# Slots' branch first, time mix six steps behind, both outputs summed in one accumulator

### Which function is being tuned?

```python
# time mix (xt = layernorm(x) of the branch's input, x_prev = xt shifted by one)
K = (xt*mk + x_prev*(1-mk)) @ Wk.T;  V = (... mv ...) @ Wv.T;  R = sigmoid((... mr ...) @ Wr.T)
S_t = S_{t-1} * decay + K_t
y = (R * ((S*first + K) * V)) @ Wo.T
# slots
h = gelu(ctx @ w1 + b1);  logits = (h @ w2 + b2) / (|tau| + 0.1)
alpha = softmax over the 8 largest of 64, zero elsewhere
si = (alpha.T @ x) / alpha.sum(tokens)
S_new = GRU(si, slot_init);  y = layernorm(S_new + attention(S_new)) * ln_g + ln_b
out = (alpha @ (y @ wvp + bvp)) @ wo + bo
```

### What does the change do?

The slots' branch of each group (turn, hidden layer, logits, best eight) is no longer issued beside the time mix of the group: the time mix runs six steps behind, so that groups 0 to 2 are issued in the loop and groups 3 to 7 between the steps of the slots' update. GpSimd's adds of the normed input to ACC and the first five fills of x_sorted come ahead of the first difference. rw has a buffer for each group; y is no longer added on its own: the Wo product and the slots' product of a group are summed in PSUM and added to ACC with one instruction (the slots' values are doubled, as the sum is halved). AT moves into VN's memory, whose fill with ones moves back.

```diff
-        rw = [SM[:, 2048 + 512 * i:2048 + 512 * i + 512] for i in range(2)]
+        rw = [BIG[:, GW * i:GW * i + GW] for i in range(NG)]
...
         assert o + NT * P <= 4 * NTOK
-        AT = BIG[0:SLOTS, 0:NTOK]
+        VN = sb("VN", [P, NT, NH, DHP])
+        AT = VN[0:SLOTS, :, :, :].rearrange("p t h d -> p (t h d)")[:, 0:NTOK]
...
+        LAG = 6
...
-            nc.gpsimd.memset(VN[:, :, :, DH:DHP], 1.0).then_inc(fills, 1)
...
+            nc.gpsimd.memset(FT[:, :, :], 0.0).then_inc(pool_step, 1)
+            pool.wait_ge(pool_step, 2)
+            nc.gpsimd.memset(FT[:, :, C + 1:C + 2], -1.0).then_inc(pool_step, 1)
+            pool.wait_ge(ld_small, 16 * 6)
+            pool.wait_ge(pool_step, 3)
             def difference(i):
...
-            difference(0)
-            root("x", 3)
-            root("xn", 2)
-            difference(1)
-            root("xn", 3)
-            nc.gpsimd.memset(FT[:, :, :], 0.0).then_inc(pool_step, 1)
-            pool.wait_ge(pool_step, 4)
-            nc.gpsimd.memset(FT[:, :, C + 1:C + 2], -1.0).then_inc(pool_step, 1)
-            pool.wait_ge(ld_small, 16 * 6)
-            pool.wait_ge(pool_step, 5)
...
-            for n in range(max(NFILL, NG)):
-                if 2 <= n < NG:
-                    difference(n)
-                if 1 <= n <= 4:
-                    q = n - 1
-                    pool.wait_ge(xn_quarter, n)
-                    nc.gpsimd.tensor_tensor(ACC[:, quarter(q), :], ACC[:, quarter(q), :], XN[:, quarter(q), 0:C],
-                                            ALU.add).then_inc(xn_added, 1)
-                if n < NFILL:
-                    fill(n)
+            root("x", 3)
+            root("xn", 2)
+            fill(0)
+            root("xn", 3)
+            for q in range(4):
+                pool.wait_ge(xn_quarter, q + 1)
+                nc.gpsimd.tensor_tensor(ACC[:, quarter(q), :], ACC[:, quarter(q), :], XN[:, quarter(q), 0:C],
+                                        ALU.add).then_inc(xn_added, 1)
+                fill(q + 1)
+            for i in range(NG):
+                difference(i)
+                if 5 + i < NFILL:
+                    fill(5 + i)
...
             expert_rows(3)
+            nc.gpsimd.memset(VN[:, :, :, DH:DHP], 1.0).then_inc(fills, 1)
             root("x2", 0)
...
+            def mix_products(i):
+                pe.wait_ge(mix_ready, i + 1)
+                pe.wait_ge(mixr_ready, i + 1)
+                if i >= 1:
+                    pe.wait_ge(kv_used, i)
+                    pe.wait_ge(r_ready, i)
+                for j, w in enumerate(("Wk", "Wv", "Wr")):
+                    last = mm(bank[4 + j], m0[w], mixed[i % 2][j], start=True, stop=True)
+                last.then_inc(kvr_ready, 1)
+            def slot_sums(b, groups):
+                for g in groups:
+                    if b == 1 or g == 0:
+                        pe.wait_ge(alpha_ready, 1 if b == 0 else 2 + g - GB)
+                    for n in range(g * TG, (g + 1) * TG):
+                        last = mm(bank[7][64 * b:64 * b + 64, 0:C + 1], LG[:, n, :], XN[:, n, :],
+                                  start=(n == b * GB * TG), stop=(n == (b + 1) * GB * TG - 1))
+                return last
...
+            for s in range(NG + 2):
+                if s < NG:
+                    xn_turn(s)
+                if s >= LAG - 1:
+                    xh_turn(s - LAG + 1)
+                if 1 <= s <= NG:
+                    hidden(s - 1)
+                if s == 1:
+                    pe.wait_ge(col_ready, 2)
+                    mm(bank[7][0:64, 0:1], m0["w1b"], col_t[:, 3:4], start=True, stop=True).then_inc(pre_mm, 1)
+                if s >= 2:
+                    logits(s - 2)
+                if s >= LAG + 1:
+                    mix_products(s - LAG - 1)
+            xh_turn(5)
+            slot_sums(0, range(GB))
+            slot_sums(1, range(GB, NG)).then_inc(slot_pe, 1)
+            mix_products(3)
...
+            xh_turn(6)
             alpha_turn(1)
+            mix_products(4)
+            xh_turn(7)
+            alpha_turn(2)
             pe.wait_ge(slot_dve, 5)
-            tr(bank[4][:, 0:P], sn_t, ident).then_inc(slot_pe, 1)
-            alpha_turn(2)
+            tr(turned_slots, sn_t, ident).then_inc(slot_pe, 1)
             pe.wait_ge(slot_act, 4)
-            mm(bank[5][0:32, 0:P], m1["wq"], snT_t, start=True, stop=True)
-            mm(bank[5][0:32, P:2 * P], m1["wk"], snT_t, start=True, stop=True)
-            mm(bank[6][:, 0:P], snT_t, m1["wv"], start=True, stop=True).then_inc(slot_pe, 1)
-            alpha_turn(3)
+            mm(bank[2][0:32, 0:P], m1["wq"], snT_t, start=True, stop=True)
+            mm(bank[2][0:32, P:2 * P], m1["wk"], snT_t, start=True, stop=True)
+            mm(bank[3][:, 0:P], snT_t, m1["wv"], start=True, stop=True).then_inc(slot_pe, 1)
+            mix_products(5)
             pe.wait_ge(slot_dve, 6)
             mm(bank[7][:, 0:P], qk_t[:, 0, :], qk_t[:, 1, :], start=True, stop=True).then_inc(slot_pe, 1)
+            alpha_turn(3)
             alpha_turn(4)
+            mix_products(6)
...
-            meet(pe, 2)
-            pe.wait_ge(alphaTs_ready, NG)
             for g in range(NG):
+                if g == 0:
+                    pe.wait_ge(alphaTs_ready, NG)
                 if g >= 2:
                     pe.wait_ge(x1_ready, g - 1)
+                pe.wait_ge(rw_ready, g + 1)
+                for t in range(TG):
+                    mm(bank4[1 + g % 2][:, t, :], rw[g][:, t * P:(t + 1) * P], m0["Wo"], start=(t == 0), stop=False,
+                       skip_group_check=True)
+                if g == 0:
+                    meet(pe, 2)
                 for t in range(TG):
                     o = g * GW + t * P
-                    last = mm(bank4[1 + g % 2][:, t, :], AT[:, o:o + P], SVO[:, g // GB, :], start=True, stop=True)
+                    last = mm(bank4[1 + g % 2][:, t, :], AT[:, o:o + P], SVO[:, g // GB, :], start=False, stop=(t == TG - 1),
+                              skip_group_check=True)
                 last.then_inc(o_ready, 1)
...
+            for s in range(NG + 2):
+                if s < NG:
+                    xn_turned(s)
+                if 1 <= s <= NG:
+                    hidden(s - 1)
+                if s == NG:
+                    exponentials(0)
+                if s >= LAG - 1:
+                    xh_turned(s - LAG + 1)
+                if LAG - 2 <= s:
+                    second_norm(s - LAG + 2)
+                if s >= LAG + 1:
+                    receptance(s - LAG - 1)
+            exponentials(1)
+            xh_turned(5)
+            second_norm(6)
+            receptance(3)
...
+            def mix(i):
+                b, o = i // GB, (i % GB) * GW
+                dve.wait_ge(dif_ready, i + 1)
+                if i >= 2:
+                    dve.wait_ge(kvr_ready, i - 1)
+                prev = XT[:, b, o:o + GW]
+                for j, w in enumerate(("mk", "mv")):
+                    last = V.scalar_tensor_tensor(out=mixed[i % 2][j], in0=dif[i % 2], scalar=co[w], in1=prev,
+                                                  op0=ALU.mult, op1=ALU.add)
+                last.then_inc(mix_ready, 1)
+            def key_sums(i):
+                dve.wait_ge(kvr_ready, i + 1)
+                init = 0.0 if i % GB == 0 else SS[(i - 1) % 2][:, GW - 1:GW]
+                st.wait()
+                st(V.tensor_tensor_scan(SS[i % 2], DEC[:, :], bank[4], init, ALU.mult, ALU.add))
+            def first_added(i):
+                st.wait()
+                st(V.scalar_tensor_tensor(out=rw[i], in0=SS[i % 2], scalar=col_t[:, 1:2], in1=bank[4],
+                                          op0=ALU.mult, op1=ALU.add))
+            def gated(i):
+                st.wait()
+                dve.wait_ge(r_ready, i + 1)
+                V.tensor_tensor(rw[i], rw[i], bank[5], ALU.mult).then_inc(kv_used, 1)
+                dve.wait_ge(kv_used, i + 1)
+                V.scalar_tensor_tensor(out=rw[i], in0=rT[i % 2], scalar=1.0, in1=rw[i],
+                                       op0=ALU.add, op1=ALU.mult).then_inc(rw_ready, 1)
+            for s in range(2, NG + 2):
+                if s >= LAG + 1:
+                    mix(s - LAG - 1)
+                if s >= LAG + 2:
+                    key_sums(s - LAG - 2)
+                    first_added(s - LAG - 2)
+                    gated(s - LAG - 2)
+                best_eight(s - 2)
+                if s in (2, 3):
+                    norm_step(s)
+                if s == LAG:
                     alpha_start(0)
...
+            alpha_finish(0)
+            mix(3)
             alpha_finish(1)
+            key_sums(2)
+            first_added(2)
+            gated(2)
+            mix(4)
...
+            key_sums(4)
             dve.wait_ge(slot_act, 3)
             st(V.tensor_tensor(z_t, m0["slot2"], n_t, ALU.subtract))
             st.wait()
             st(V.tensor_tensor(z_t, z_t, rz_t[:, P:2 * P], ALU.mult))
```

(215 more changed lines are left out.)

35 lines of the change are left out of this document (16 added, 19 removed).

### What does the profiler show before the change?

One profiled execution on the slowest core, in us unless ns is written; L12 is line 12 of the kernel. 1 busy time (PEld: TensorE's weight loads), 2 busy tenths in 40 slices (PEclk: granted clock), 3 DMA queues, 4 the chain that ended last, 5 costly groups with the idle time before them and its releaser, 6 DMA issues.

```text
span 773.6 us, 16710 instructions
## 1 busy us (share of the span) xinstructions
PE 622.7 (80%) x5346; PEld 448.6 (58%) x5346; DVE 530.7 (69%) x1495; ACT 464.3 (60%) x1184; POOL 420.2 (54%) x398
## 2 busy tenths in 40 slices
PE   0597856878666589998988999979999999999950
PEld 0254454755333356665656666635665899898940
DVE  6989874665977679998999999745555343333328
ACT  2534303267577789998999999944432456565620
POOL 4876100291166799999999778841000255444530
PEclk9879977558798859999999999999999999999985
DMA  8043200000058874644656830020000122222239
GB/s 291 25 113 93 56 28 1 0 1 1 4 127 187 218 182 69 104 65 66 100 83 111 111 46 2 3 110 0 1 1 0 44 74 68 69 71 66 68 98 269
DMA packets 77796, 58.53 MB, mean 76 GB/s; under 512 B 6688, under 2 KB 73760, under 8 KB 77472
## 3 DMA queue, kind: packets, MB, share of 16 engines
q1 hardware_dynamic: 73312, 48.69, 28.7%
q0 software_dynamic: 4416, 8.99, 4.2%
HBM read 34.82 MB, written 22.83 MB: 75 GB/s over the span
## 4 chain that ended last, share of the span: by engine, by line
PE 35%; POOL 19%; DVE 16%; issue 14%; DMA 9%; ACT 5%; SPq 1%; POOLq 0%; DVEq 0%; ACTq 0%
DMA y_by_choice<-BIG,DSTI 7%; POOL SM L589 6%; POOL x_sorted L557 6%; POOL R L589 4%; PE PS L982 4%; PE PS L1011 3%; PE PS L1003 3%; PE PS L943 3%; PE PS L891 3%; PE PS L944 3%; PE PS L661 2%; DVE ACC L1878 2%; PE PS L909 2%; PE PS L881 2%; PE PS L617 2%
## 5 line engine op out<-in xcount | busy, mean ns | idle before, releaser
L1232 ACT ACTIVATE SM<-PS,NM 128x128 f32<-128x128 f32 x512 | 150.2, 402 | 16.2 <-DVE NM L1779 15.6
L608 POOL DMA_INDIRECT y_by_choice<-BIG,DSTI x72 | 69.0, 958 | 153.6 <-DVE BIG L1872 142.7
L589 POOL TENSOR_TENSOR SM<-SM,M 128x512 f32<-128x512 f32 x77 | 97.3, 1274 | 9.2 <-ACT SM L1243 8.5
L1305 ACT ACTIVATE BIG<-PS,CO 128x256 f32<-128x256 f32 x144 | 63.7, 473 | 55.9 <-PE PS L1003 55.9
L477 POOL TENSOR_TENSOR RS<-VE,MH 128x8 f32<-128x8 f32 (+1 forms) x25 | 41.2, 1652 | 99.1 <-DVE VE L1343 72.4
L1775 DVE COPY_PREDICATED PS<-M,PS 128x512 f32<-128x512 uint32 x120 | 82.9, 691 | 14.5 <-PE PS L881 11.3
L1779 DVE TENSOR_REDUCE NM<-PS 128x4 f32<-128x512 f32 x128 | 88.1, 688 | 3.4
L1243 ACT COPY SM<-PS 128x512 f32<-128x512 f32 x128 | 80.9, 634 | 3.8 <-PE PS L891 3.8
L557 POOL DMA_INDIRECT x_sorted<-BIG,PJI x64 | 66.3, 1036 | 29.8 <-issue 29.6
L891 PE MATMUL PS<-M,SM 128*128 128x128 f32 x512 | 72.3, 286 | 0.0
L1011 PE MATMUL PS<-BIG 128*128 128x128 f32 x576 | 70.7, 276 | 1.4 <-DVE BIG L1872 1.4
(11 more groups left out here) (299 smaller groups left out, 1315.9 us busy)
## 6 DMA issues: line engine op xcount, KB each, us to landing
x_sorted<-SM SPq DMA_DIRECT2D x7, 715.0 KB, 5.8
BIG<-x_sorted SPq DMA_DIRECT2D x37, 130.0 KB, 2.2
BIG<-y_by_choice SPq DMA_DIRECT2D x16, 256.0 KB, 5.2
BIG<-k_parts SPq DMA_DIRECT2D x28, 144.0 KB
q_parts<-SM SPq DMA_DIRECT2D x8, 384.0 KB, 2.6
k_parts<-R SPq DMA_DIRECT2D x8, 384.0 KB, 3.4
BIG<-q_parts SPq DMA_DIRECT2D x32, 96.0 KB
BIG<-k_parts SPq DMA_DIRECT2D x32, 96.0 KB
```

Source lines behind the costliest of these rows:

```text
L589: nc.gpsimd.tensor_tensor(PC4[i % RT], PT4[i % RT], m2["maskcur"].unsqueeze(1).broadcast_to([P, HQ, P]), ALU.mult).then_inc(pc_ready, 1)
L608: pool.indirect_dma_start(y_dram, bass.IndirectOffsetOnAxis(ap=DSTI[:, t:t + 1], axis=0), YB[t], None).then_inc(y_sent[t], 16)
L1232: last = A(P4[i % R3][:, h, :], PSQ[i % 2][:, h, P:2 * P], ACT.Exp, bias=NM[:, i % 2, h:h + 1])
```

### How long did it take before?

| | |
|---|---|
| median of 3 runs | 775.99 us |
| the profiled execution | 775.41 us, span 773.6 us |
| TensorE clock granted, mean | 0.904 |
| busy: PE, VectorE, ScalarE, GpSimd | 622.7, 530.7, 464.3, 420.2 us |
| first stage, to the first slot product | 139.89 us |

### What happened to the run time?

Faster: a run takes 0.95% less time than it did.

The kernel with the change takes 769.53 us (median of 4 runs, 766.27 to 770.04) where the kernel before takes 776.21 us (4 runs). The ratio is 0.9905, 95% interval 0.9876 to 0.9933: 6.7 us less, 769 us having been predicted. In a second set of runs on one chip it was 768.21 against 775.55 us, 0.9905 again.

What follows compares the result with a forecast made beforehand. VectorE was taken to set the pace, with gaps in the slots' update. Terms: 4.8 + 20.2 us off, 13 + 1.9 + 3 us on, 7 us less, giving 769 us, range 761 to 777.

Steps and rivals of the forecast that it cites:

- 20.2 us of idle time filled: VectorE's idle time in four stretches, 2.8, 2.6, 6.3 and 8.5 us, could be filled with later groups' time mix.
- 3 us of hand-overs: In the weave, small steps queuing behind large ones were guessed to add 3 us.
- 13 us of new waiting ahead of GpSimd's first difference: Four x_sorted fills, each awaiting a transfer, delay the difference to about 54 us; VectorE, done at about 41, waits.
- 4.8 us for eight adds saved: Eight adds of y into ACC, 0.60 us each, all on the path, are removed.
- 1.9 us for one more group of products at the low clock: Behind the update, Wo products stand before each group's slot products; one more group on the path adds 1.9 us.
- The later stages follow one to one: Stages behind the changed one should shift by the same amount, as the chain of waits passes through its end.
- The strongest way to slower: Woven work delays the slots' steps as much as it fills; 14.8 us stay lost, about 784 us; slower overall 0.13.

### Why was the prediction right?

The time came out as forecast, 769.5 against 769 us. The slots' values came 8.7 us earlier, where the terms ahead of them gave 9.0; one term behind them failed, and that its error and a loss further on cancelled is luck. Ahead of them too the sizes were off and made up for each other.

**The main cause of the measured gain** is the weave, the time mix issued between the steps of the slots' update. It fills VectorE's gaps there, and it gives TensorE products to do, so that the summed products behind the update run at the full clock. With the weave alone undone the kernel took 803.9 us, against 768.2 us with it. Of that, 22.8 us arise ahead of the slots' values (153.5 for 130.75 us) and 14.7 us behind them (32.7 for 18.0 us). The first figure holds more than the update's own gaps: with five groups in one stretch and no slots' work between them, VectorE also waited 12.4 us for their products. The other part of the change, both outputs summed in PSUM, gains only beside the weave. With order and weave kept and the outputs added apart, the kernel took 0.9946 of the time before (4.2 us less), and with the sum 0.9905 (7.3 us less).

**20.2 us of idle time filled, less 3 us of hand-overs, 17.2 us net: nearly right, 15.0 us.** VectorE was idle for 18.5 us between 105 and 140 us before (the slots' values started at 139.4 us) and is for 4.7 us between 105 and 130 us after. That is 13.8 us. Of the other two stretches counted, the one from 90 to 105 us gave 2.0 us and the one from 30 to 45 us took 0.8: 15.0 us in all.

**13 us of new waiting ahead of GpSimd's first difference, which VectorE's first mix needs: right in cause, 11.6 us in size, at other times.** VectorE's slots' work ahead of that mix was to end at 41 us, a time for which no row was given, and the difference to come at 54 us, behind four fills of x_sorted that each wait for a transfer. The work ended at 50.7 us, and the difference began at 56.6 us; VectorE waited 6.9 us for it, and before that 4.0 us for logits. One reason for the late end is TensorE's low rate, which its products' times show and the column of granted clocks does not: the hidden layer's products took 1.97 us each until 40 us, where the kernel before had them at 1.07 us from 29 us on, so a step of the slots' branch took 4.8 us. It is not the only one: in a second profile of the changed kernel, with these products at 1.07 us from 32 to 37 us, the work ended at 47.5 us. There VectorE waited 8.8 us for the difference and the mix began 1.4 us earlier, so the fills set its time. VectorE's idle time rose by 9.25 us from 45 to 60 us and by 2.35 us in the other stretches up to 90 us, 11.6 us in all with 30 to 45 us left out. With the four fills moved behind the differences the kernel took 759.1 us, 9.1 us less than the change: that is what this order gives away.

**4.8 us for eight adds saved: right for VectorE's work, a gain within the change only.** Six of the eight adds stand on the chain of waits before, where all were counted. VectorE's work ahead of the slots' values fell by 5.4 us (106.8 to 101.4 us), and adding the outputs apart in the changed kernel cost 2.4 to 3.7 us, near what the runs can tell apart. With the sum in PSUM as the only change, the slots' values came just 1.6 us earlier, and the kernel was slower as a whole.

**1.9 us for one more group of products at the low clock: the step that failed.** It counted one group on the path and took the low clock as given. At the low clock (granted 0.50) a group takes 4.0 us with the Wo products in it and TensorE binds through all eight. With the sum as the only change the stretch from the slots' values to the last add grew from 17.8 to 32.8 us, and the kernel took 790.5 us, 15 us slower than before. By itself the term is 15 us; in the changed kernel it was 0.2 us (18.0 for 17.8 us), for the granted clock was 1.00. That the clock follows what TensorE did before was tested. With twenty products that nothing reads, put between the steps of the update in the kernel with the sum alone, the granted clock behind the update went from 0.50 to 1.00. Four products went from 2.00 to 1.09 us and the time from 790.5 to 781.8 us, though the slots' values came 3.3 us later. The Trainium skill says of the clock in TensorE: Matmul & The Clock Gate, "What's actually happening": "the default state is throttled, and activity releases the throttle." These two kernels agree with it in direction; a stretch where it did not hold is told below.

**The later stages follow one to one: nearly.** The gain was 8.7 us at the slots' values and 9.4 us where TensorE turns the fourth group's tokens for the next layer, then 7.0 us at the gate behind it (ScalarE's R). In between the changed kernel's chain had a granted clock of 0.53 and the kernel before 0.75, with 1.00 in its first products (start, us, what), first the kernel before:

```profile
181.42 0.63 PE PS L617 x4
182.05 1.73 PE PS L750 x16
183.78 4.39 PE PS L759 x6
188.19 0.70 ACT R L1129
```

and after the change:

```profile
171.99 1.09 PE PS L617 x4
173.08 3.21 PE PS L782 x16
176.29 4.91 PE PS L791 x6
181.22 0.70 ACT R L1186
```

From turn to gate it is 9.2 us for 6.8. No run shows why the clock differs there. At the end of the profiled execution 5.3 us of span are left, by the medians of two sets of runs 6.7 and 7.3 us.

**The strongest way to slower**, that the woven steps delay the update by what they fill, did not happen: VectorE's idle time there fell from 18.5 to 4.7 us. The way that was not named was the one that the sum alone took, to 790.5 us.

### What carries over to other kernels?

Price a product that is moved into a stage at the clock of that stage, for all groups, and ask whether the move itself changes that clock: the same sum in PSUM cost 15 us behind an update that left TensorE little to do, and 0.2 us behind one that kept it at work. When a branch is put ahead, look at what else stands in the in-order list of the engine that opens the other branch: four small fills, each waiting for a transfer, cost 7 to 9 us here. Parts of a change have to be tried together and apart: the sum in PSUM read as a loss by itself (790.5 for 775.6 us), while order and weave without it kept about half of the gain.

### What did the runs show of the hardware?

TensorE stayed at the low clock through unbroken work. With the sum alone it was busy for 10.00 of 10 us in three stretches in a row, from 140 to 170 us, with a granted clock of 0.50 throughout. The same products behind a busier update had 1.00 from the first on. The Trainium skill, TensorE: Matmul & The Clock Gate, "What's actually happening", has activity release the throttle; in these 30 us unbroken work did not, and the measurement decides. Why the clock stayed low there is open: no run varied the products themselves.

VectorE's mixes depend on what GpSimd does beside them: in the changed kernel two of them took 3.30 us beside GpSimd's multiply and add, in the kernel with four fills moved behind the differences 2.19 us for the first pair, and in the kernel before 1.40 us for the pair at 62.84 us, while GpSimd was idle. The Trainium skill, SBUF — State Buffer, "SBUF: two separate sides", says that a VectorE operation with two SBUF inputs and a GpSimd operation that reads SBUF take turns at a shared pair of ports, each for its whole length; these rows agree with that in direction.
